# The last part of a conv, Mamba and graph-attention kernel: five chunks of gathered slots in place of four, TensorE sums the products of three of them

## The chip, the cores and the metric

The kernel runs on one core of one Trainium2 chip. The metric is device time in microseconds (us), lower is better. A core has five engines that run their own instruction streams in order and meet at semaphores: TensorE (PE: matmuls; its weight loads are shown as PEld), VectorE (DVE), ScalarE (ACT), GpSimd (POOL), and SyncE (SP), which here only issues DMAs. PE, DVE and ACT reach PSUM, the matmul result memory, with 8 banks of 512 f32 for each of 128 partitions.

## The reference

A residual block on x of shape (8, 16, 16, 64): a deformable convolution, then a bidirectional Mamba layer, then the part that matters here, a graph-attention router over 2048 nodes with a mixture of four small experts. Its core:

```python
h = (x_flat @ W_gat).reshape(M, HEADS, NUM_EXPERTS)       # 4 heads, 4 experts
e = leaky_relu(a_src[src] + a_dst[dst], negative_slope=0.2)
e_max = segment_max(e, dst)
ee = exp(e - e_max[dst])
denom = segment_sum(ee, dst)
agg = segment_sum(h[src] * (ee / denom[dst])[:, :, None], dst)   # softmax-weighted sum of neighbour rows
scores = layernorm(agg + b_gat).reshape(M, HEADS, NUM_EXPERTS).mean(1)
topk_s, topk_i = top_k(scores, 2); w = softmax(topk_s)
out = sum over experts of gate[e] * (gelu(x @ W1[e] + b1[e]) @ W2[e] + b2[e])
```

## The kernel before, in words

Node n sits on partition n // 16 at place j = n % 16 (`NPO` = 16). The edges that count have been sorted earlier into `W` = 56 slots for each partition: a slot is one source row, needed by one of the partition's 16 nodes. `pen` holds 0 where a slot belongs to node j and a large negative number elsewhere, so each slot is computed for all 16 nodes and the exponential makes the wrong ones zero.

The last part starts when the table `node_rows` (20 numbers for each node: 16 of h, 4 of a_src) is in DRAM. Then four streams run side by side:

- POOL gathers, one indirect DMA for each of the 56 slots (L620), into `nb`; slot w counts up the semaphore `nb_in{c}` of its chunk c.
- DVE runs the online softmax over chunks of slots, given by `W_AT` (four chunks of 14). For one chunk of w slots: copy the rows so that slots are innermost (L1838), add a_dst and `pen` (L1839), take the maximum over the slots (L1840), five small steps on the running maximum (L1841 to L1844), leaky relu and subtraction (L1736, L1846), then signal `e_in`. ACT takes two exponentials: of `g1`, the factor by which the old sums shrink (L1245), and of the chunk (L1247, into PSUM banks 2 and 3). DVE scales `den` and `acc` (L1848, L1849), sums the exponentials (L1851, L1852), multiplies them with h, one instruction for each head, into `prod` (L1855: 4 instructions of 64w elements), sums `prod` over the slots (L1857: 256w elements) and adds the result to `acc` (L1858). Each step waits for the one before.
- The eight expert passes (two halves of the tokens by four experts; number n = 0 to 7). For each one PE multiplies with W1 into PSUM banks 6 and 7 (L1009, inline in the loop), ACT takes the gelu (`hidden(n)`, L1215), and PE multiplies with W2 (`expert_out(n)`, L996). The W1 product of pass n+1 stands on PE ahead of `expert_out(n)` and waits for the gelu of pass n, since both use banks 6 and 7. After pass 3 ACT copies the first half out of PSUM (`experts_read`, L1223), and PE waits for it before it writes the bias of the second half (L985).
- On ACT the passes are placed by hand between the exponentials: `EARLY` = 2 passes first, then passes up to `MIDDLE` = 5, and from there one pass behind the exponentials of each chunk. A change between gelu and exponential costs an ACT_TABLE_LOAD.

After the last chunk DVE normalises `acc`, makes the layernorm, the top-2 gate (L1860 to L1883), and combines the experts, with POOL's help; three DMAs write the output. Nothing of other engines' work is left by then but two small ACT steps.

PE executes in program order: what stands behind `expert_out(7)` runs only after it.

Of the kernel before, what the change touches and what calls it, by code (L numbers as in the profile page):

```python
# [32 lines left out]
W = 56  # L33
# [14 lines left out]
ROW = HE + HEADS
# [48 lines left out]
def program(nc, a, out):  # L97
    with ExitStack() as ctx:
        def sb(name, shape, dt=F32):
            return ctx.enter_context(nc.sbuf_tensor(name, shape, dt))  # L100

        def sem(name):
            return ctx.enter_context(nc.semaphore(name))


        ps = ctx.enter_context(nc.psum_tensor("ps", [P, 8, 512], F32))

        def banks(lo, n, parts=P):
            return ps[0:parts, lo:lo + n, :].rearrange("p b n -> p (b n)")
# [15 lines left out]
        ident = sb("ident", [P, P])  # L125
# [162 lines left out]
        a_e, b_e = (ar(HEADS * NPO * W).rearrange("p (h j w) -> p h j w", h=HEADS, j=NPO) for _ in range(2))  # L288
# [6 lines left out]
        assert ar.top <= x1_at + T  # L295
        e_c = left_w.rearrange("p h j w -> p (h j w)")

        def chunk_products(wc):
            return prod[:, 0:HE * NPO * wc].rearrange("p (h x j w) -> p h x j w", h=HEADS, x=EXP, j=NPO)

        def chunk_exp(wc):
            return banks(2, 2)[:, 0:HEADS * NPO * wc].rearrange("p (h j w) -> p h j w", h=HEADS, j=NPO)

        def chunk_rows(wc):
            return nb_t[:, 0:ROW * wc].rearrange("p (r w) -> p r w", r=ROW)

        def chunk_weights(wc):
            return e_c[:, 0:HEADS * NPO * wc].rearrange("p (h j w) -> p h j w", h=HEADS, j=NPO)
        ar.top = x1_at + T
        prod = ar(HE * NPO * WC_MAX)  # L310
# [56 lines left out]
            dtw_psum dtw_ready sp_relu sp_abs sp_exp sp_ln dt_ready uu_ready nega_ready diag_ready  # L367
            own_ready base_psum base_read pay_ready ell_psum idx_ready left_psum left_count left_known
            ell_read look_read rows_kept rows_out c_in0 c_in1 c_in2 c_in3 bx_in b_psum b_made bt_psum bt_ready ut_psum ut_ready ub_ready ub_put bx_ready bx_put da_ready scan_ready last_ready g_ready g_used da_zero yg_ready
            fold_in fold_const fold_psum fold_ready rest_t_psum rest_t_ready b2_ready t2_psum stats2 t2_ready v_ready vt_psum vt_ready h_psum h_ready tab_out last_in nb_in0 nb_in1 nb_in2 nb_in3 e_in exp_ready  # L370
            hid_psum hid_ready eo_psum eo_read gate_ready
            left_step pause_step left_idx_ready left_row_in left_out left_in left_e left_exp late_ready out_ready out2_ready out_done""".split()
        s = {n: sem(n) for n in names}
# [108 lines left out]
        def _(g):  # L482
# [152 lines left out]
        def _(pe):  # L635
# [352 lines left out]
            def expert_out(n):  # L988
                h, e = n // EXP, n % EXP
                if e == 0:  # L990
                    expert_bias(h)
                pe.wait_ge(s["hid_ready"], n + 1)
                for jl in range(8):
                    o = 256 * (jl % 2) + C * e
                    at = 512 * (jl % 2) + P * (jl // 2)
                    m = pe.matmul(ps[:, 4 * (jl // 4) + (jl % 4) // 2, o:o + C], hid[n % 2][:, at:at + P], w2[:, e, :],  # L996
                                  start=False, stop=True, skip_group_check=True)
                m.then_inc(s["eo_psum"], 1)
# [13 lines left out]
                    expert_out(n - 1)  # L1012
            expert_out(2 * EXP - 1)


        @block.scalar
        def _(act):
            f = act.activation
            k = Link(act, s["act_step"])
# [106 lines left out]
            cols = [slice(HALF * hf, HALF * hf + HALF) for hf in range(2)]  # L1126
# [51 lines left out]
            for n in range(STATES):  # L1178
# [21 lines left out]
                m = 1 if n == 0 else n + 2  # L1200
# [9 lines left out]
            def hidden(n):  # L1210
                h, e = n // EXP, n % EXP
                act.wait_ge(s["hid_psum"], n + 1)
                if n >= 2:
                    act.wait_ge(s["eo_psum"], n - 1)
                f(hid[n % 2], banks(6, 2), ACT.Gelu, bias=b1[:, e:e + 1]).then_inc(s["hid_ready"], 1)  # L1215
                if e == 0 and h:
                    experts_read()

            def experts_read():
                act.wait_ge(s["eo_psum"], EXP)  # L1220
                for hf in range(2):
                    j0 = 4 * hf
                    f(eo[:, j0:j0 + 4].rearrange("p j e c -> p (j e c)"), banks(4 * hf, 2), ACT.Copy).then_inc(s["eo_read"], 1)  # L1223
# [18 lines left out]
            for c in range(WCH):  # L1242

                act.wait_ge(s["e_in"], c + 2)
                f(g1[:], g1[:], ACT.Exp).then_inc(s["exp_ready"], 1)  # L1245
                e_w = chunk_weights(W_AT[c + 1] - W_AT[c])
                f(chunk_exp(W_AT[c + 1] - W_AT[c]), e_w, ACT.Exp).then_inc(s["exp_ready"], 1)  # L1247
                if MIDDLE + c < 2 * EXP:
                    hidden(MIDDLE + c)
            act.wait_ge(s["ln_var"], 10)  # L1250
            f(gs[:, 4, :], gs[:, 3, :], ACT.Sqrt).then_inc(s["ln_std"], 1)
            act.wait_ge(s["ln_var"], 11)
# [4 lines left out]
        def _(v):  # L1257
            k = Link(v, s["dve_step"])

            def bc(ap, axis, n):  # L1260
                shape = list(ap.unsqueeze(axis).shape)
                shape[axis] = n
                return ap.unsqueeze(axis).to_broadcast(shape)

            tt, ts, stt = v.tensor_tensor, v.tensor_scalar, v.scalar_tensor_tensor
# [372 lines left out]
            for hf in range(2):  # L1638
                cols = slice(HALF * hf, HALF * hf + HALF)
# [95 lines left out]
            def lrelu(dst, src):  # L1735
                return stt(out=dst, in0=src, scalar=0.2, in1=src, op0=ALU.mult, op1=ALU.max)  # L1736
# [28 lines left out]
            def flat(x):  # L1765
                return x.rearrange("p h j w -> p (h j) w")
# [66 lines left out]
            for c in range(WCH):  # L1833

                ww, wc = slice(W_AT[c], W_AT[c + 1]), W_AT[c + 1] - W_AT[c]
                e_w, p_w, x_w, n_w = chunk_weights(wc), chunk_products(wc), chunk_exp(wc), chunk_rows(wc)
                v.wait_ge(s[f"nb_in{c}"], 16 * wc)
                k(v.tensor_copy(n_w, nb[:, ww, :].rearrange("p w r -> p r w")))  # L1838
                k(tt(e_w, a_e[:, :, :, ww], bc(n_w[:, HE:ROW], 2, NPO), ALU.add))  # L1839
                k(v.tensor_reduce(out=mx[:], in_=e_w, axis=AX, op=ALU.max))  # L1840
                k(tt(amax[:], amax[:], mx[:], ALU.max))  # L1841
                k(lrelu(mx[:], amax[:]))
                k(tt(g1[:], mcur[:], mx[:], ALU.subtract))
                k.go(v.tensor_copy(mcur[:], mx[:]))  # L1844
                k(lrelu(flat(e_w), flat(e_w)))
                tt(flat(e_w), flat(e_w), bc(mc2, 2, wc), ALU.subtract).then_inc(s["e_in"], 1)  # L1846
                v.wait_ge(s["exp_ready"], 2 * c + 3)
                k.go(tt(den[:], den[:], g1[:], ALU.mult))  # L1848
                k(tt(acc[:], acc[:], bc(g1[:], 2, EXP), ALU.mult))  # L1849
                v.wait_ge(s["exp_ready"], 2 * c + 4)  # L1850
                k(v.tensor_reduce(out=mx[:], in_=x_w, axis=AX, op=ALU.add))  # L1851
                k.go(tt(den[:], den[:], mx[:], ALU.add))  # L1852
                for h in range(HEADS):

                    k.go(tt(p_w[:, h], bc(x_w[:, h], 1, EXP), bc(n_w[:, EXP * h:EXP * h + EXP], 2, NPO), ALU.mult))  # L1855
                k.wait()
# [104 lines left out]
```

## Time and profile before

| | us |
|---|---|
| median of 3 runs (641.54 to 641.96) | 641.64 |
| the profiled execution | 641.78 |
| its span, first to last instruction | 640.0 |
| outside the span | 1.78 |
| DVE busy | 516.4 (81%) |
| PE busy | 500.6 (78%) |
| first chunk's first DVE instruction (L1838) starts at | 542.99 |
| the instruction behind the last chunk (L1860) starts at | 618.22 |

The page shows the span in 40 slices of 16 us; the part that the change touches fills the slices 34 to 39. Times in the rows are from the start of the span. PE's f32 matmul shows as two records, each with its own weight load.

### The profile page before, as it was taken

The page shows a single profiled execution, that of the slowest core. Times are in us where ns is not written, and L with a number is a line of the kernel's source. Part 1 is how long each engine was busy: PE and PEld are TensorE (multiplying, and loading weights), DVE is VectorE, ACT ScalarE, POOL GpSimd, SP SyncE. Part 2 cuts the span into 40 slices and gives each one's busy share as a digit, 9 for nine tenths or more (in the row PEclk, how much of TensorE's full clock was granted, in tenths as well). Part 3 has the DMA queues.
Part 4 walks back from the last instruction along what each step waited for, and adds up shares of the span by engine and source line. Part 5 has one row for each costly group of instructions (what it writes and reads, how often), then busy time and mean ns, then how long its engine had stood idle before and what let it go on. Part 6 is the DMA issues. An engine that isn't in the chain of part 4 may idle for free.

```text
span 640.0 us, 7578 instructions
## 1 busy us (share of the span) xinstructions
PE 500.6 (78%) x2779; PEld 329.5 (51%) x2779; DVE 516.4 (81%) x820; ACT 294.7 (46%) x487; POOL 329.1 (51%) x189
## 2 busy tenths in 40 slices
PE   2896989987993998978789898899999979943200
PEld 2255878876982894424535344355544545722200
DVE  4999996997499343379496999999999885499997
ACT  2441413515132035778866768668758313522210
POOL 5253161455054000044586888889889627777103
PEclk9796578987697599988598999999999995555555
DMA  7410000000000001030263656646646200011000
GB/s 205 104 38 1 1 1 3 2 10 1 1 1 8 2 9 47 22 126 18 65 203 121 221 163 210 203 164 208 219 165 215 80 14 9 8 9 8 3 1 33
DMA packets 28439, 46.70 MB, mean 73 GB/s; under 512 B 16016, under 2 KB 18352, under 8 KB 28080
## 3 DMA queue, kind: packets, MB, share of 16 engines
q1 hardware_dynamic: 26608, 45.63, 22.2%
q0 software_dynamic: 1792, 0.58, 1.5%
q8 instruction: 22, 0.36, 0.2%
q14 instruction: 17, 0.14, 0.1%
HBM read 44.42 MB, written 1.77 MB: 72 GB/s over the span
## 4 chain that ended last, share of the span: by engine, by line
DVE 47%; PE 34%; ACT 10%; issue 4%; POOL 3%; DMA 1%; DVEq 0%; SPq 0%; POOLq 0%; ACTq 0%
DVE arena L1669 11%; PE ps L691 7%; PE ps L883 6%; POOL arena L574 3%; DVE arena L1444 3%; DVE ps L1657 3%; PE ps L713 3%; DVE arena L1855 3%; DVE g L1857 2%; DVE arena L1459 2%; PE ps L996 2%; PE ps L739 2%; PE ps L857 2%; PE ps L1009 2%; DVE arena L1490 1%
## 5 line engine op out<-in xcount | busy, mean ns | idle before, releaser
L1669 DVE TENSOR_TENSOR_SCAN arena<-arena,ps 128x1024 f32<-128x1024 f32 x64 | 143.5, 2275 | 19.3 <-ACT arena L1188 11.1
L574 POOL TENSOR_TENSOR arena<-arena 128x1024 f32<-128x1024 f32 x48 | 113.1, 2363 | 34.9 <-DVE arena L1669 21.0
L883 PE MATMUL ps<-arena,ident 128*128 128x512 f32 x256 | 123.4, 605 | 0.5
L548 POOL TENSOR_TENSOR arena<-arena 128x1536 f32<-128x1536 f32 (+2 forms) x16 | 65.6, 4106 | 108.6 <-DVE arena L1348 57.6
L1188 ACT ACTIVATE arena<-arena,neg_a 128x1020 f32<-128x1020 f32 x64 | 72.8, 1143 | 46.4 <-DVE arena L1669 44.1
L691 PE MATMUL ps<-arena 128*128 128x64 f32 x576 | 81.0, 311 | 12.5 <-DVE x_tok L1376 12.5
L691 PEld LDWEIGHTS ps<-arena 128*128 128x128 f32 x576 | 80.2, 227 | 13.0 <-issue 12.9
L620 POOL DMA_INDIRECT arena<-node_rows,src_idx x56 | 55.7, 995 | 31.3 <-issue 16.8
L883 PEld LDWEIGHTS ps<-arena,ident 128*128 128x128 f32 x256 | 47.2, 194 | 42.5 <-issue 33.6
L1070 ACT ACTIVATE arena<-ps 128x768 f32<-128x768 f32 x48 | 37.2, 809 | 48.5 <-PE ps L739 48.5
L1173 ACT ACTIVATE arena<-arena,b_col 128x128 f32<-128x128 f32 x192 | 58.4, 386 | 0.0
L1053 ACT ACTIVATE arena<-ps 128x288 f32<-128x288 f32 x32 | 13.1, 410 | 89.2 <-PE ps L676 50.1
L739 PE MATMUL ps<-ident,arena 128*128 128x128 f32 x288 | 43.5, 303 | 6.8 <-DVE arena L1459 6.2
L739 PEld LDWEIGHTS ps<-ident,arena 128*128 128x128 f32 x288 | 35.4, 155 | 18.4 <-ACT arena L1070 7.0
L578 POOL TENSOR_TENSOR arena<-arena 32x2048 bf16<-32x2048 f32 x2 | 8.1, 4073 | 67.8 <-DVE arena L1620 67.8
L1657 DVE TENSOR_TENSOR ps<-arena,ps 128x1024 f32<-128x1024 f32 x32 | 38.7, 1209 | 1.1 <-PE ps L850 1.0
L996 PEld LDWEIGHTS ps<-w,arena 128*128 128x128 f32 x128 | 28.2, 331 | 19.5 <-ACT arena L1215 11.5
L996 PE MATMUL ps<-w,arena 128*128 128x64 f32 x128 | 29.1, 422 | 11.1 <-ACT arena L1215 11.1
L574 POOL TENSOR_TENSOR arena<-arena,cs 128x1024 f32<-128x1024 f32 x15 | 35.5, 2365 | 1.3 <-PE ps L883 0.2
L676 PE MATMUL ps<-w_cv,arena 64*128 64x288 f32 x64 | 28.6, 534 | 7.4 <-ACT arena L1053 7.4
L850 PE MATMUL ps<-arena,sel 96*128 96x512 bf16 x64 | 19.8, 391 | 14.9 <-DVE arena L1669 12.3
L874 PEld LDWEIGHTS ps<-ident,arena 128*128 128x128 f32 x192 | 23.1, 152 | 16.1 <-issue 11.1
(354 smaller groups left out, 840.8 us busy)
## 6 DMA issues: line engine op xcount, KB each, us to landing
arena<-state_rows SPq DMA_DIRECT2D x56, 512.0 KB, 4.4
cs<-state_rows SPq DMA_DIRECT2D x16, 512.0 KB, 4.4
arena<-dram_edges SPq DMA_DIRECT2D x2, 1024.0 KB, 8.8
arena<-dram_x SPq DMA_DIRECT2D x2, 512.0 KB, 4.5
arena<-node_rows,src_idx POOLq DMA_INDIRECT x56, 2.7
x_tok<-dram_x SPq DMA_DIRECT2D x1, 512.0 KB, 11.1
res_scratch<-x_tok SPq DMA_DIRECT2D x4, 128.0 KB, 2.0
arena<-res_scratch SPq DMA_DIRECT2D x1, 512.0 KB, 3.4
```

The lines of the kernel that those rows point to most:

```text
L548: g.tensor_tensor(s_buf[i % 2][:, kk], wy[:, i, kk].unsqueeze(3).to_broadcast([P, nk, HEIGHT, WIDTH]), wx[:, i, kk].unsqueeze(2).to_broadc ...
L574: g.tensor_tensor(gg[n % 2], hh[n % 2], cs[n % GROUP], ALU.mult).then_inc(s["g_ready"], 1)
L620: g.indirect_dma_start(out=nb[:, w, :], out_offset=None, in_=tab_d, in_offset=bass.IndirectOffsetOnAxis(ap=src_idx[:, w:w + 1], axis=0)).t ...
L691: m = pe.matmul(o, s_t[i % 2][:, 2 * t + tau, :], xk[b % 2][:, tau, C * t:C * t + C], start=(t == 0 and tau == 0), stop=(t == K2 - 1 and t ...
L739: m = pe.transpose(ps[:, 2 * (n % 2) + v // 4, (v % 4) * P:(v % 4) * P + P], s_rows[i % 2][:, t // 2, (t % 2) * P:(t % 2) * P + P], ident[:])
L883: m = pe.matmul(ps[:, 4 + q, :], ident[:], gg[n % 2][:, 512 * q:512 * q + 512], start=False, stop=True, skip_group_check=True)
L996: m = pe.matmul(ps[:, 4 * (jl // 4) + (jl % 4) // 2, o:o + C], hid[n % 2][:, at:at + P], w2[:, e, :], start=False, stop=True, skip_group_c ...
L1070: f(s_t[i % 2][:, 6 * q:6 * q + 6, :].rearrange("p n q -> p (n q)"), banks(2 * (n % 2), 2)[:, 0:6 * P], ACT.Copy).then_inc(s["st_ready"], 1)
L1173: m = f(ub[a % 2][:, P * q:P * q + P], u_tok[blk][:, P * q:P * q + P], ACT.Copy, scale=b_col[blk // 2][:, (blk % 2) * (HALF // P) + q, n % ...
L1188: f(da[n % 2].rearrange("p (b s) -> p b s", s=SEQ)[:, :, lo:lo + SEQ - 1], dtv[d][:, c0:c0 + HALF].rearrange("p (b s) -> p b s", s=SEQ)[:, ...
L1657: tt(b, uu[d][:, c0:c0 + HALF], b, ALU.mult).then_inc(s["b_made"], 1)
L1669: v.tensor_tensor_scan(o, x0, x1, 0.0, ALU.mult, ALU.add).then_inc(s["scan_ready"], 1)
```

## The change

The slots are divided as 16, 14, 12, 8 and 6 (`W_AT`). The products of chunks 1, 2 and 3 (the middle three) are no longer summed by DVE: behind all expert passes PE gets one f32 matmul for each slot, with the identity as weights and that slot's 256 products as moving operand, which all accumulate in one PSUM bank. A slot's 256 products don't lie together: slots are innermost, so the operand steps by 14, 12 or 8 f32. DVE adds the bank to `acc` in the next chunk, ahead of that chunk's scaling (L1861), and waits there for `sum_psum`. Chunks 1 and 3 write their products into `b_e`, the others into `prod`. ACT's passes are placed anew: one pass fewer ahead of the first chunk (`MIDDLE` 3), passes 3, 4 and 5 behind chunk 0, passes 6 and 7 behind chunk 1.

```diff
-W_AT = (0, 14, 28, 42, W)
+W_AT = (0, 16, 30, 42, 50, W)
+PE_CHUNKS = (1, 2, 3)
+HIDDEN_AFTER = ((3, 4, 5), (6, 7), (), (), ())
...
-EARLY, MIDDLE = 2, 5
+EARLY, MIDDLE = 2, 3
...
             expert_out(2 * EXP - 1)
+            for m, c in enumerate(PE_CHUNKS):
+                wc = W_AT[c + 1] - W_AT[c]
+                cols = chunk_products(wc, c % 2).rearrange("p h x j w -> p (h x j) w")
+                pe.wait_ge(s["prod_ready"], m + 1)
+                for w in range(wc):
+                    mm = pe.matmul(ps[:, 6 + c % 2, 0:HE * NPO], ident[:], cols[:, :, w], start=(w == 0), stop=(w == wc - 1))
+                mm.then_inc(s["sum_psum"], 1)
...
-                if MIDDLE + c < 2 * EXP:
-                    hidden(MIDDLE + c)
+                for n in HIDDEN_AFTER[c]:
+                    hidden(n)
...
                 k.go(tt(den[:], den[:], g1[:], ALU.mult))
+                if c - 1 in PE_CHUNKS:
+                    v.wait_ge(s["sum_psum"], PE_CHUNKS.index(c - 1) + 1)
+                    k(tt(acc[:], acc[:], ps[:, 6 + (c - 1) % 2, 0:HE * NPO].rearrange("p (h x j) -> p h x j", h=HEADS, x=EXP), ALU.add))
                 k(tt(acc[:], acc[:], bc(g1[:], 2, EXP), ALU.mult))
...
                 for h in range(HEADS):
-                    k.go(tt(p_w[:, h], bc(x_w[:, h], 1, EXP), bc(n_w[:, EXP * h:EXP * h + EXP], 2, NPO), ALU.mult))
+                    m = tt(p_w[:, h], bc(x_w[:, h], 1, EXP), bc(n_w[:, EXP * h:EXP * h + EXP], 2, NPO), ALU.mult)
+                    if h == HEADS - 1 and c in PE_CHUNKS:
+                        m.then_inc(s["prod_ready"], 1)
+                    else:
+                        k.go(m)
                 k.wait()
-                k(v.tensor_reduce(out=g4[:], in_=p_w, axis=AX, op=ALU.add))
-                k(tt(acc[:], acc[:], g4[:], ALU.add))
+                if c in PE_CHUNKS:
+                    v.wait_ge(s["prod_ready"], PE_CHUNKS.index(c) + 1)
+                else:
+                    k(v.tensor_reduce(out=g4[:], in_=p_w, axis=AX, op=ALU.add))
+                    k(tt(acc[:], acc[:], g4[:], ALU.add))
```

DVE, from the middle of a chunk to its end. Before, chunk 1 with 14 slots (`g` is the sum over the slots, `arena` the products):

```order
L1848 TENSOR_TENSOR den<-den,g 128x64 [waits exp_ready]
L1849 TENSOR_TENSOR acc<-acc,g 128x256
L1851 TENSOR_REDUCE mx<-ps 128x64 [waits exp_ready,dve_step]
L1852 TENSOR_TENSOR den<-den,mx 128x64 [waits dve_step]
L1855 TENSOR_TENSOR arena<-ps,arena 128x896 x4
L1857 TENSOR_REDUCE g<-arena 128x256 [waits dve_step]
L1858 TENSOR_TENSOR acc<-acc,g 128x256 [waits dve_step]
L1838 COPY arena<-arena 128x280 [waits nb_in2,dve_step]
```

and now the first chunk that adds PE's sum, chunk 2 with 12 slots, from the end of chunk 1 on:

```order
L1867 TENSOR_TENSOR arena<-ps,arena 128x896 x4
L1848 COPY arena<-arena 128x240 [waits nb_in2,prod_ready,dve_step]
...
L1856 TENSOR_TENSOR arena<-arena,mcur 128x768 [waits dve_step]
L1858 TENSOR_TENSOR den<-den,g 128x64 [waits exp_ready]
L1861 TENSOR_TENSOR acc<-acc,ps 128x256 [waits sum_psum]
L1862 TENSOR_TENSOR acc<-acc,g 128x256 [waits dve_step]
L1864 TENSOR_REDUCE mx<-ps 128x64 [waits exp_ready,dve_step]
```

The reduction and the addition behind the products are gone from chunk 1, and an addition with a wait for PE stands in front of chunk 2's scaling. The order on PE, at its end, was before

```order
L996 MATMUL ps<-w,arena 128x64 [waits hid_ready]
L996 MATMUL ps<-w,arena 128x64 x7
L1009 MATMUL ps<-arena,w 128x512 [waits hid_ready]
L1009 MATMUL ps<-arena,w 128x512
L996 MATMUL ps<-w,arena 128x64 [waits hid_ready]
L996 MATMUL ps<-w,arena 128x64 x7
L996 MATMUL ps<-w,arena 128x64 [waits hid_ready]
L996 MATMUL ps<-w,arena 128x64 x7
```

and now goes on behind the last expert pass (L998 is `expert_out`, `ident` the weights):

```order
L998 MATMUL ps<-w,arena 128x64 [waits hid_ready]
L998 MATMUL ps<-w,arena 128x64 x7
L1022 MATMUL ps<-arena,ident 128x256 [waits prod_ready]
L1022 MATMUL ps<-arena,ident 128x256 x13
L1022 MATMUL ps<-arena,ident 128x256 [waits prod_ready]
L1022 MATMUL ps<-arena,ident 128x256 x11
L1022 MATMUL ps<-arena,ident 128x256 [waits prod_ready]
L1022 MATMUL ps<-arena,ident 128x256 x7
```

Here 34 matmuls came in behind everything PE had. On ACT the passes (L1225) stand now like this around the exponentials (L1255, L1257) of chunks 0 and 1:

```order
L1225 ACTIVATE arena<-ps,b 128x1024 [waits hid_psum]
L1255 ACT_TABLE_LOAD
L1255 ACTIVATE g<-g 128x64 [waits e_in]
L1257 ACTIVATE ps<-arena 128x1024
L1225 ACT_TABLE_LOAD [waits eo_psum]
L1225 ACTIVATE arena<-ps,b 128x1024 [waits hid_psum]
L1225 ACTIVATE arena<-ps,b 128x1024 [waits eo_psum,hid_psum]
L1233 ACTIVATE arena<-ps 128x1024 [waits eo_psum]
L1233 ACTIVATE arena<-ps 128x1024
L1225 ACTIVATE arena<-ps,b 128x1024 [waits eo_psum,hid_psum]
L1255 ACT_TABLE_LOAD
L1255 ACTIVATE g<-g 128x64 [waits e_in]
```

Three passes and the two copies moved from ahead of chunk 0's exponentials, or from behind later chunks, to the place between chunks 0 and 1.

## Rows read from the trace of the kernel before

**Rows 1.** The page: granted PE clock in 40 slices, in tenths of full speed.
```profile
PEclk9796578987697599988598999999999995555555
```

**Rows 2.** Stretch: us, busy of PE, PEld, DVE, ACT, POOL (x instructions), PEclk, DMA share, GB/s.
```profile
594.00:620.00 26.00, 3.68 (x16) 3.49 (x16) 24.77 (x29) 3.66 (x5) 0.94 (x1) 0.50 0.02 1
```

**Rows 3.** DVE timeline, chunks 0 and 2: start, us, line, operation [idle before, releaser].
```profile
542.99 0.43 DVE L1838 COPY arena<-arena 128x280 f32<-128x280 f32 x1 [6.22 <-DMA arena<-node_rows,src_idx]
...
557.29 0.22 DVE L1848 TENSOR_TENSOR den<-den,g 128x64 f32<-128x64 f32 x1 [8.50 <-ACT g L1245]
...
584.70 0.43 DVE L1838 COPY arena<-arena 128x280 f32<-128x280 f32 x1
...
589.41 1.09 DVE L1846 TENSOR_TENSOR arena<-arena,mcur 128x896 f32<-128x896 f32 x1
...
590.97 0.42 DVE L1849 TENSOR_TENSOR acc<-acc,g 128x256 f32<-128x256 f32 x1
591.71 1.09 DVE L1851 TENSOR_REDUCE mx<-ps 128x64 f32<-128x896 f32 x1 [0.32 <-ACT ps L1247]
...
597.09 3.89 DVE L1857 TENSOR_REDUCE g<-arena 128x256 f32<-128x3584 f32 x1
...
601.46 0.42 DVE L1838 COPY arena<-arena 128x280 f32<-128x280 f32 x1
...
618.22 0.19 DVE L1860 TENSOR_SCALAR den<-den 128x64 f32<-128x64 f32 x1
```

**Rows 4.** POOL timeline: the gathers of the 14th, 16th and 42nd slot.
```profile
539.60 0.94 POOL L620 DMA_INDIRECT arena<-node_rows,src_idx  x1 [0.30 <-issue]
...
542.10 0.94 POOL L620 DMA_INDIRECT arena<-node_rows,src_idx  x1 [0.30 <-issue]
...
576.23 0.94 POOL L620 DMA_INDIRECT arena<-node_rows,src_idx  x1 [0.30 <-issue]
```

**Rows 5.** ACT timeline: copies out of PSUM, a table, the chunk's exponential, a gelu.
```profile
553.76 1.94 ACT L1223 ACTIVATE arena<-ps 128x1024 f32<-128x1024 f32 x2 [2.48 <-PE ps L996]
555.71 1.28 ACT L1245 ACT_TABLE_LOAD   x1
...
557.17 0.90 ACT L1247 ACTIVATE ps<-arena 128x896 f32<-128x896 f32 x1
...
559.39 1.11 ACT L1215 ACTIVATE arena<-ps,b 128x1024 f32<-128x1024 f32 x1
```

**Rows 6.** PE timeline: expert passes; L1009 is W1, L996 is W2, L985 the bias.
```profile
542.42 2.08 PE L1009 MATMUL ps<-arena,w 64*128 64x512 f32 x4
544.43 3.67 PE L996 MATMUL ps<-w,arena 128*128 128x64 f32 x16
548.04 2.08 PE L1009 MATMUL ps<-arena,w 64*128 64x512 f32 x4
...
555.75 1.89 PE L985 MATMUL ps<-arena,sel 96*128 96x512 bf16 x4
557.43 3.51 PE L996 MATMUL ps<-w,arena 128*128 128x64 f32 x16
```

**Rows 7.** PEld timeline, granted clock 0.50: f32 matmuls of 512 contiguous columns, back to back.
```profile
308.79 0.34 PEld L890 LDWEIGHTS ps<-arena,diag_d 128*128 128x128 f32 x1 [0.52 <-issue]
309.64 0.34 PEld L890 LDWEIGHTS ps<-arena,diag_d 128*128 128x128 f32 x1 [0.52 <-issue]
```

**Rows 8.** PE timeline, all at clock 1.00: 512 contiguous columns (L883); strided weights (L904).
```profile
507.10 0.96 PE L904 MATMUL ps<-o_w,arena 128*128 128x84 f32 x4
507.90 0.49 PE L899 MATMUL ps<-hrow,arena 128*128 128x168 f32 x2
...
509.02 3.64 PE L883 MATMUL ps<-arena,ident 128*128 128x512 f32 x8
```

**Rows 9.** PE timeline: two like groups of 512-column matmuls, the first after idle.
```profile
279.67 5.13 PE L829 MATMUL ps<-arena,xp_w 128*96 128x512 f32 x8 [4.49 <-ACT arena L1136]
284.64 3.60 PE L833 MATMUL ps<-arena,dt_w 128*128 128x512 f32 x8
```

More of the change, by code:

```diff
@@ L296, in program, with chunk_products @@
         e_c = left_w.rearrange("p h j w -> p (h j w)")
-        def chunk_products(wc):
-            return prod[:, 0:HE * NPO * wc].rearrange("p (h x j w) -> p h x j w", h=HEADS, x=EXP, j=NPO)
+        def chunk_products(wc, other):
+            return (b_e.rearrange("p h j w -> p (h j w)") if other else prod)[:, 0:HE * NPO * wc].rearrange("p (h x j w) -> p h x j w", h=HEADS, x=EXP, j=NPO)
         def chunk_exp(wc):
@@ L369, in program @@
             ell_read look_read rows_kept rows_out c_in0 c_in1 c_in2 c_in3 bx_in b_psum b_made bt_psum bt_ready ut_psum ut_ready ub_ready ub_put bx_ready bx_put da_ready scan_ready last_ready g_ready g_used da_zero yg_ready
-            fold_in fold_const fold_psum fold_ready rest_t_psum rest_t_ready b2_ready t2_psum stats2 t2_ready v_ready vt_psum vt_ready h_psum h_ready tab_out last_in nb_in0 nb_in1 nb_in2 nb_in3 e_in exp_ready
+            fold_in fold_const fold_psum fold_ready rest_t_psum rest_t_ready b2_ready t2_psum stats2 t2_ready v_ready vt_psum vt_ready h_psum h_ready tab_out last_in nb_in0 nb_in1 nb_in2 nb_in3 nb_in4 prod_ready sum_psum e_in exp_ready
             hid_psum hid_ready eo_psum eo_read gate_ready
@@ L1835, in _ @@
                 ww, wc = slice(W_AT[c], W_AT[c + 1]), W_AT[c + 1] - W_AT[c]
-                e_w, p_w, x_w, n_w = chunk_weights(wc), chunk_products(wc), chunk_exp(wc), chunk_rows(wc)
+                e_w, p_w, x_w, n_w = chunk_weights(wc), chunk_products(wc, c % 2 if c in PE_CHUNKS else 0), chunk_exp(wc), chunk_rows(wc)
                 v.wait_ge(s[f"nb_in{c}"], 16 * wc)
```

## The prediction, made before the changed kernel was run

> **What bounds the kernel now.** I read the page first, then the timelines of the last part, engine by engine, since the change touches nothing ahead of it. Behind the gathers this part is a chain on DVE: in the 26 us from 594 on DVE is busy for 24.77 and PE for 3.68 [rows 2]. DVE starts the first chunk at 542.99, when the 14th gather has landed, then stands 8.50 us because ACT still has gelus ahead of the exponentials, and from 557.29 it runs with almost no gap to the end of the last chunk, 618.22 [rows 3]. One chunk of 14 slots takes 601.46 - 584.70 = 16.76 us. PE's granted clock is 0.5 (1.2 GHz) in all of the last slices, although PE is nearly always busy until about 566 [rows 1]. PE's idle time behind that is what the change wants to use.
>
> **A chunk in pieces** (14 slots, from [rows 3]). (a) copy to the end of the subtraction: 589.41 + 1.09 - 584.70 = 5.80. (b) from there to the scaling of `acc`: 590.97 - 590.50 = 0.47. (c) scaling and the wait for the exponential: 591.71 - 590.97 = 0.74. (d) sum of the exponentials and products: 597.09 - 591.71 = 5.38. (e) the reduction of the products, 3.89 long and 3.92 with the gap behind it, and (f) adding it, 0.45: together 601.46 - 597.09 = 4.37. Sum 16.76. DVE's speed: 3584 elements take 3.89 us and 896 take 1.09, so 960 elements in a us. By it a slot costs in (a) 20 + 4 x 64 elements, 0.2875 us; in (d) 5 x 64, 0.333; in (e) 256, 0.267.
>
> **What DVE saves.** Chunks 1 to 3 lose (e) and (f); the addition comes back one chunk later, in front of the scaling, where (c) becomes two steps of 0.46, 0.92 in place of 0.74 (the exponential is done by then). One more chunk adds its fixed share. By these pieces, without any wait for PE:
> - Chunk 0 (16 slots) starts when the 16th gather is in. The 14th ended at 540.54 and DVE started 2.45 later [rows 3, 4]; the 16th ends at 543.04, so DVE starts at 545.49. 6.37 + 0.47 + 0.84 + 6.05 + 4.45 + 0.45 = 18.63, to 564.12. The 8.50 us wait for ACT is gone: only gelu 2 stands ahead, and (a) ends at 551.87.
> - Chunk 1 (14): 564.12 + 5.80 + 0.47 + 0.74 + 5.38 = 576.51.
> - Chunk 2 needs the 42nd gather, which ends at 577.17 [rows 4]; with 2.45 more DVE starts at 579.62, 3.1 us idle. (a) 5.22 and (b) 0.47: it wants chunk 1's sum at 585.3.
> Going on without a wait for PE, chunk 2 takes 5.22 + 0.47 + 0.92 + 4.71 = 11.32, chunk 3 (8 slots) 4.07 + 0.47 + 0.92 + 3.38 = 8.84, chunk 4 (6 slots) 3.50 + 0.47 + 0.92 + 2.71 + 1.79 + 0.45 = 9.84, and the chain would end at 609.6, which is 8.6 us ahead of 618.22. This is the most that the change can give.
>
> **When PE can start its sums.** The sums stand behind `expert_out(7)`, so the experts decide. Per pass PE needs 544.43 - 542.42 = 2.01 for W1 and 548.04 - 544.43 = 3.61 for W2, and 557.43 - 555.75 = 1.68 for a bias [rows 6]. ACT: table 1.28, gelu 1.11, two copies 1.94 [rows 5].
> - W2 of pass 2 ends at 548.04 as before; the W1 product of pass 4 waits for gelu 3, and that stands behind chunk 0's exponentials: 551.87 + 0.04, then 1.16 for both exponentials (0.90 for 896 elements, 1.0 for 1024), 1.28 table, 1.11 gelu: 555.5. PE stands 7.5 us.
> - W1 of pass 4 to 557.56, W2 of pass 3 to 561.2; ACT's copies 561.3 to 563.2; bias to 564.95.
> - From here PE is the limit (each gelu is done earlier): W2 of 4, W1 of 6, W2 of 5, W1 of 7, W2 of 6, W2 of 7: 564.95 + 4 x 3.61 + 2 x 2.01 = 583.4.
> So chunk 1's sum, whose products are ready at 576.5, starts at 583.4, 1.9 us before DVE wants its result.
>
> **The price of one slot on PE, p.** Not in the trace as such: an f32 matmul of 256 columns, the moving operand stepping 8 to 14 f32, weights hidden. Two records of 256 columns, so as much as one record of 512.
> - Below: 512 contiguous columns at clock 1.00 take 3.64 / 8 = 0.455 [rows 8].
> - At clock 0.50 the same takes 309.64 - 308.79 = 0.85 [rows 7].
> - The step: L904 reads weights every 16th f32, at clock 1.00, in (507.90 - 507.10) / 4 = 0.20 for a record [rows 8]. Contiguous weights took 3.61 / 16 = 0.226 at half clock [rows 6], so 0.113 at full clock. A stepped read is 0.20 / 128 = 1.56 ns for each column where a contiguous one is below 0.9; 2 x 256 columns then take 0.80, even at full clock. At half clock the matmul itself needs 0.85, and the read hides in it.
> - Above: if step and clock multiply, 0.85 x 0.20 / 0.113 = 1.5.
> I take p = 0.80: nearest rows for the read, and close to the half-clock price, so that the clock hardly matters.
> The Trainium skill (Advanced Engine Details and Errata, section Memory Cachelines) says that reads from SBUF are at full speed while they stay in one 16-byte line, and that one line for each access pays a penalty. The step here, 32 to 56 bytes, is past it; the page has no price. By it p is above the contiguous 0.455 even when the clock is full, as L904 shows for weights; without it p could be 0.455. The end would be at 626.6 by the one and near 619.4 by the other (rival 1).
>
> **The sum.**
> - Sum 1 ends at 583.4 + 14p = 594.6. DVE wanted it at 585.3 and stands 9.3 us. Behind the waiting addition stand all of DVE's remaining steps, so ACT and PE wait with it.
> - From there 0.05 + 0.92 + (d) for 12 slots 4.71 = 5.68: chunk 2's products at 600.3. Sum 2 ends 12p later, 609.9. Chunk 3's own first part, (a) for 8 slots 4.07 + 0.47, hides in it, 5.06 us of waiting are left.
> - 0.05 + 0.92 + 3.38 = 4.35: products at 614.2. Sum 3 ends 8p later, 620.6; chunk 4's first part 3.97 hides in it.
> - 0.05 + 0.92 + (d) 2.71 + (e) 1.79 + (f) 0.45 = 5.92: 626.6.
> In one formula: end = 583.4 + 34p + 5.68 + 4.35 + 5.92 = 599.35 + 34p. Against 618.22 this is 8.3 us later for p = 0.80. Break-even is p = 0.555. The three sums lie on the path one after the other, since DVE has only the first part of one chunk to do while PE works; DVE's 3.9 us of reduction for 14 slots became 11.2 on PE. All that comes behind 618.22 shifts, unchanged. Profiled time 641.78 + 8.3 = 650.1; the median of the runs is 0.14 below the profiled one, no difference here. Forecast **650.1 us**, p from 0.72 to 0.95 gives 647.4 to 655.2.
>
> **Rivals.**
> 1. The step costs nothing and the clock rises soon after each sum starts. A like group after 4.49 us idle took 5.13 where 3.60 is the full-clock time, 1.53 more [rows 9]. Sum 1: 583.4 + 14 x 0.455 + 1.53 = 591.3; the others likewise 5.46 + 1.53 and 3.64 + 1.53. 599.35 + 15.5 + 4.6 = 619.4, so 643.0; with PEld's spacing as the price (half of [rows 7], 0.427) 642.0. For it: sums of 7 to 12 us keep PE fully busy. Against: L904, and that the clock stayed at 0.5 through some 30 us of busy PE before [rows 1].
> 2. Faster: as 1, but the clock is full from the first sum on, or PE reaches the sums with it risen. p = 0.43 to 0.455 throughout: sum 3 (3.6) then hides in chunk 4's first part (3.97), end about 583.4 + 26 x 0.44 + 5.68 + 4.35 + 3.97 + 5.87 = 614.7, so 638.3. This decides from p below 0.555 and needs PE's idle stretches of 5.7 and 4.3 us between the sums not to lower the clock, and a free step.
> 3. Step and clock multiply, p 1.1 to 1.5: 599.35 + 37 to 51, so 660 to 674. Against: a read that is slower than the array should hide in the array's slower clock.
> 4. The move of the passes doesn't do what it says, so chunk 0's exponentials still wait. By the order only gelu 2 is ahead of them, and it ended at 540.05 by the pattern of before; it would cost nothing anyway, since PE, not DVE, sets the end.
>
> **Chances.** Forecast case 0.62; rival 1 0.15; rival 2 0.11; rival 3 0.10; others 0.02. The range of 8 in 10 takes in the forecast case and most of rival 1, and part of what lies just above: 641.5 to 657.0. A measurement of this kernel tells about 0.2% (1.3 us) from no change. Faster 0.12 (rival 2 and the rest), within it 0.10 (rival 1's lower half), slower 0.78.
>
> **What would show it.** Right: DVE's L1861 waits for PE three times, by about 9, 5 and 2.5 us; L1022 x28 ends about 11 us after it starts; chunk 0's L1848 no longer waits 8.5 us; a short wait for the gather ahead of chunk 2. Wrong: records of L1022 spaced by 0.2 us (p near 0.45) with PEclk at 1.0 in that stretch, or L998 ending well ahead of 583, or L1861 without a wait. A PE clock of 1.0 with spacing near 0.4 would say that the step sets the price; 0.5 with 0.43 leaves step and clock undivided.

## The result, and the profile after

| | before | changed | ratio |
|---|---|---|---|
| median of the timed runs, us | 641.75 (641.54 to 641.96) | 653.72 (653.32 to 654.92) | 1.0188, 95% interval 1.0172 to 1.0204 |
| the profiled execution, us | 641.78 | 653.32 | |
| its span, us | 640.0 | 651.6 | |
| DVE busy in it, us | 516.4 | 510.5 | |
| the step behind the last chunk starts at | 618.22 | 629.75 | |

The changed kernel is 12.0 us, 1.9%, slower. All of it lies ahead of the step behind the last chunk: that step moved by 11.53, the span by 11.6. The forecast was 650.1, with a range of 641.5 to 657.0.

Two profiled executions don't reach this part at the same time, even where the programs ahead of it are alike. POOL's first gather, which nothing in the change touches, started at 522.72 before and at 523.31 in the changed kernel:

```profile
522.72 1.16 POOL L620 DMA_INDIRECT arena<-node_rows,src_idx  x1 [14.54 <-DMA node_rows<-hrow]
```

```profile
523.31 1.16 POOL L622 DMA_INDIRECT arena<-node_rows,src_idx  x1 [14.54 <-DMA node_rows<-hrow]
```

So 0.6 of the 11.53 us is a later start, and 10.9 (95.50 against 106.44 from the first gather to the step behind the last chunk) belong to the part itself. In the runs below the first gather started between 522.28 and 524.52; where times of two profiled executions are compared to better than 2 us, they are counted from it.

DVE has less to do than before and is later. Its timeline in the changed kernel (start, us, line and operation, idle time before with its releaser), where [rows 3] stood for the kernel before:

```profile
544.99 0.49 DVE L1848 COPY arena<-arena 128x320 f32<-128x320 f32 x1 [7.65 <-DMA arena<-node_rows,src_idx]
...
551.72 0.23 DVE L1858 TENSOR_TENSOR den<-den,g 128x64 f32<-128x64 f32 x1 [0.32 <-ACT g L1255]
...
563.77 0.44 DVE L1848 COPY arena<-arena 128x280 f32<-128x280 f32 x1
...
580.27 0.37 DVE L1848 COPY arena<-arena 128x240 f32<-128x240 f32 x1 [4.15 <-DMA arena<-node_rows,src_idx]
...
595.03 0.42 DVE L1861 TENSOR_TENSOR acc<-acc,ps 128x256 f32<-128x256 f32 x1 [8.99 <-PE ps L1022]
...
600.71 0.30 DVE L1848 COPY arena<-arena 128x160 f32<-128x160 f32 x1
...
611.78 0.42 DVE L1861 TENSOR_TENSOR acc<-acc,ps 128x256 f32<-128x256 f32 x1 [6.45 <-PE ps L1022]
...
616.13 0.27 DVE L1848 COPY arena<-arena 128x120 f32<-128x120 f32 x1
...
623.89 0.42 DVE L1861 TENSOR_TENSOR acc<-acc,ps 128x256 f32<-128x256 f32 x1 [3.70 <-PE ps L1022]
...
629.75 0.19 DVE L1879 TENSOR_SCALAR den<-den 128x64 f32<-128x64 f32 x1
```

The 8.50 us wait for ACT of [rows 3] is gone (L1858 waits 0.32 in chunk 0): two passes, 3 and 4, and the two copies have left the place ahead of chunk 0's exponentials (`MIDDLE` went from 5 to 3, not one pass but two), while pass 5 stood behind chunk 0 before as well. In its place stand three waits for PE's sums at L1861, 8.99 + 6.45 + 3.70 = 19.1 us, and 4.15 for the 42nd gather ahead of chunk 2. PE's timeline shows why, where [rows 6] stood:

```profile
575.54 7.09 PE L998 MATMUL ps<-w,arena 128*128 128x64 f32 x32
582.42 12.57 PE L1022 MATMUL ps<-arena,ident 128*128 128x256 f32 x28
600.67 11.07 PE L1022 MATMUL ps<-arena,ident 128*128 128x256 f32 x24 [5.69 <-DVE arena L1867]
616.10 7.76 PE L1022 MATMUL ps<-arena,ident 128*128 128x256 f32 x16 [4.35 <-DVE arena L1867]
```

The W2 products of passes 6 and 7 end just as sum 1 begins, 6.3 us behind the last product of chunk 1 (DVE's L1867 ended at 576.12). Then PE and DVE take turns: PE idles 5.69 and 4.35 us while DVE makes the next products, DVE idles while PE sums them. Stretches of PE in the changed kernel (us, busy, granted clock, DMA share, GB/s), and the spacing of the weight loads in them, one for each record:

```profile
584.00:588.00 4.00, 4.00 (x11) 0.62 0.16 7
588.00:592.00 4.00, 4.00 (x10) 1.00 0.18 8
596.00:600.00 4.00, 0.00 (x0) 0.66 0.12 5
600.00:604.00 4.00, 3.33 (x8) 0.50 0.00 0
604.00:608.00 4.00, 4.00 (x11) 0.98 0.00 0
616.00:620.00 4.00, 3.90 (x9) 0.50 0.00 0
```

```profile
588.23 0.21 PEld L1022 LDWEIGHTS ps<-arena,ident 128*128 128x128 f32 x1 [0.23 <-issue]
588.67 0.21 PEld L1022 LDWEIGHTS ps<-arena,ident 128*128 128x128 f32 x1 [0.23 <-issue]
...
604.87 0.21 PEld L1022 LDWEIGHTS ps<-arena,ident 128*128 128x128 f32 x1 [0.24 <-issue]
605.31 0.21 PEld L1022 LDWEIGHTS ps<-arena,ident 128*128 128x128 f32 x1 [0.24 <-issue]
...
617.66 0.31 PEld L1022 LDWEIGHTS ps<-arena,ident 128*128 128x128 f32 x1 [0.16 <-issue]
618.12 0.31 PEld L1022 LDWEIGHTS ps<-arena,ident 128*128 128x128 f32 x1 [0.15 <-issue]
```

The clock rose to 1.00 within each sum and fell again in the idle stretches. The spacing of the records did not follow it: 0.44 us at clock 1.00 in sum 1 and 0.44 to 0.45 in sum 2, 0.46 at clock 0.50 in sum 3 and still 0.46 in its last records, at 1.00. Contiguous columns at clock 1.00 would have given about 0.23, an estimate (half a record of 512 in [rows 8]).

### The profile page after: what moved, and what is told of

Its sections match the earlier page's. It is cut to its first block and busy times, and to the rows that moved or that the text cites. A ratio compares the mean times of both kernels' runs of the same rounds, so it can differ in the third digit from the quotient of the medians.

```text
span 651.6 us, 7732 instructions
## 1 busy us (share of the span) xinstructions
PE 531.6 (82%) x2847; PEld 346.5 (53%) x2847; DVE 510.5 (78%) x836; ACT 292.6 (45%) x487; POOL 328.1 (50%) x189
## 5 line engine op out<-in xcount | busy, mean ns | idle before, releaser
L1022 PE MATMUL ps<-arena,ident 128*128 128x256 f32 x68 | 31.4, 632 | 10.0 <-DVE arena L1867 10.0
L998 PEld LDWEIGHTS ps<-w,arena 128*128 128x128 f32 x128 | 28.2, 331 | 8.2 <-issue 7.5
## 6 DMA issues: line engine op xcount, KB each, us to landing
x_tok<-dram_x SPq DMA_DIRECT2D x1, 512.0 KB, 10.9
```

Of the source, the lines that this page charges most:

```text
L1022: mm = pe.matmul(ps[:, 6 + c % 2, 0:HE * NPO], ident[:], cols[:, :, w], start=(w == 0), stop=(w == wc - 1))
```

## The experiments

Two statements were to be told apart from others: that each sum is on the path in full, because PE comes late to it and DVE asks early for it; and that the step between the elements that PE reads sets the price of a sum, not PE's clock. Ratios are to the kernel before, on the same chip. The changed kernel itself ran only beside its own kernel before (641.75); in the other sets, on other chips, the kernel before took 642.76, 642.05 and 641.80. A difference in us to the changed kernel, or between runs of different sets, therefore carries about 1 us of doubt.

**DVE sums everything, the rest as changed.** This takes PE's sums away and keeps the five chunks and the passes' new places.

```diff
-PE_CHUNKS = (1, 2, 3)
+PE_CHUNKS = ()
```

> The changed kernel with PE_CHUNKS empty: the five chunks and the new places of the expert passes stay, DVE sums all products itself. Theory (PE's sums stand in series on the path, the chunks and the passes are harmless): DVE waits for PE nowhere. Chunk 0 as in the changed kernel to 563.8, chunk 1 16.8 us, chunk 2 14.9, chunk 3 11.1, chunk 4 9.3, so the step behind the last chunk starts near 615.8 in place of 629.75: about 639.3 us, 14 us below the changed kernel and 2.4 below the kernel before. Rival (the smaller chunks or the moved passes cost time themselves): the end stays at 620 or later and the time at or above 642.

Measured: 639.52 us (ratio 0.9961, 0.9948 to 0.9973). The DVE timeline of this run:

```profile
580.41 0.37 DVE L1848 COPY arena<-arena 128x240 f32<-128x240 f32 x1
...
595.27 0.30 DVE L1848 COPY arena<-arena 128x160 f32<-128x160 f32 x1
...
615.81 0.20 DVE L1879 TENSOR_SCALAR den<-den 128x64 f32<-128x64 f32 x1
```

Chunk 2 with 12 slots took 14.86 us here with DVE's own sum; in the changed kernel 600.71 - 580.27 = 20.44 without it. DVE waits for PE nowhere. The sums on PE cost 14.2 us against the same program without them (13.8 from the first gather), as forecast, and the other half of the change gains: 3.2 us by the medians of this set, 2.8 in the profiled executions from the first gather. The rows show one thing more. Chunk 2 starts at 580.41 here and at 580.27 in the changed kernel. What DVE saved by not summing chunk 1 went into the 4.15 us wait for the 42nd gather, so that PE's first sum could gain nothing, however fast it was.

**The slot outermost.** The products of the three chunks are laid out so that PE reads 256 contiguous f32 for a slot; DVE writes with a step instead.

```diff
-    cols = chunk_products(wc, c % 2).rearrange("p h x j w -> p (h x j) w")
+    cols = (b_e.rearrange("p h j w -> p (h j w)") if c % 2 else prod)[:, 0:HE * NPO * wc].rearrange("p (w n) -> p n w", w=wc)
...
+            if outer:
+                return flat_p.rearrange("p (w h x j) -> p h x j w", h=HEADS, x=EXP, j=NPO)
```

> The changed kernel with the products of the three middle chunks laid out with the slot outermost, so that PE reads 256 contiguous f32 for a slot; DVE writes them with a step of 256 f32. Theory (the read step sets PE's price of 0.44 us for a 256-column record at full clock): records 0.427 apart at half clock and 0.22 at full clock, the three sums take about 7.7, 7.0 and 5.7 us in place of 12.6, 11.1 and 7.8, and the time falls by up to 11 us, to about 642.3, less what DVE's stepped write costs (L1867 took 1.09 us for 896 elements). Rival (a f32 matmul of 256 columns costs 0.44 us a record whatever it reads): record spacing and sums stay, 653 us or more.

Measured: 646.91 us (1.0075, 1.0051 to 1.0099). PE's rows of this run (L1025 is the sum, L1870 the products):

```profile
581.76 8.55 PE L1025 MATMUL ps<-arena,ident 128*128 128x256 f32 x28
597.75 8.25 PE L1025 MATMUL ps<-arena,ident 128*128 128x256 f32 x24 [7.44 <-DVE arena L1870]
611.47 6.49 PE L1025 MATMUL ps<-arena,ident 128*128 128x256 f32 x16 [5.46 <-DVE arena L1870]
```

PE (us, busy, granted clock, DMA share, GB/s) in sum 1 and late in sum 2, and then the products on DVE:

```profile
582.00:586.00 4.00, 4.00 (x10) 0.50 0.20 9
604.00:606.00 2.00, 2.00 (x10) 1.00 0.00 0
```

```profile
571.43 6.26 DVE L1870 TENSOR_TENSOR arena<-ps,arena 128x896 f32<-128x896 f32 x4
...
592.40 5.30 DVE L1870 TENSOR_TENSOR arena<-ps,arena 128x768 f32<-128x768 f32 x4
```

The sums fell from 12.57, 11.07 and 7.76 to 8.55, 8.25 and 6.49, together 8.1 us less. So the read step was a good part of the price. The four product instructions of 14 slots grew from 4.07 to 6.26 us, those of 12 from 3.54 to 5.30, those of 8 from 2.48 to 3.59: a write with a step of 256 f32 costs DVE about half as much again. Of that, 2.9 us in chunks 2 and 3 are on the path, which leaves 5.2; the step behind the last chunk stood 5.2 earlier from the first gather (101.24 against 106.44; the median is 6.8 less, across chips). The rival, that a record of this form costs 0.44 whatever it reads, is out: ten contiguous records took 2 us at full clock. I had expected 11 us less without the write's share; each sum runs longer at half clock than I had allowed. There ten records took 4 us, little less than with the step, so that contiguous columns gain only once the clock has risen.

**Sum 1 ahead of two W2 products.** Only PE's order is changed.

```diff
+            pe.wait_ge(s["hid_ready"], 2 * EXP)
+            slot_sum(0)
+            expert_out(2 * EXP - 2)
+            slot_sum(1)
+            expert_out(2 * EXP - 1)
+            slot_sum(2)
```

> The changed kernel with only PE's order changed: sum 1 stands ahead of the W2 products of pass 6, sum 2 behind them and ahead of those of pass 7, sum 3 last. Theory (sum 1 starts late because it stands behind the expert passes, and every microsecond of it is on the path): sum 1 starts at about 576.9 in place of 582.4, the W2 products fit into PE's two idle stretches of 5.7 and 4.35 us, and the time falls by 5.5 to 5.8 us, to about 647.6. Rival (DVE's own chain or the gathers bound the part, the wait is only their shadow): no change, 653.3.

Measured: 648.81 us (1.0105, 1.0081 to 1.0128), 4.9 less than the changed kernel. PE's rows of this run (L1011 is the sum here):

```profile
578.04 12.63 PE L1011 MATMUL ps<-arena,ident 128*128 128x256 f32 x28 [1.22 <-ACT arena L1231]
590.49 1.91 PE L998 MATMUL ps<-w,arena 128*128 128x64 f32 x16
596.36 11.07 PE L1011 MATMUL ps<-arena,ident 128*128 128x256 f32 x24 [3.95 <-DVE arena L1873]
607.25 1.91 PE L998 MATMUL ps<-w,arena 128*128 128x64 f32 x16
611.78 7.65 PE L1011 MATMUL ps<-arena,ident 128*128 128x256 f32 x16 [2.62 <-DVE arena L1873]
```

Sum 1 started 4.4 us earlier by the rows, but this execution reached its first gather 1.2 later (524.52 for 523.31): from there sum 1 began 5.6 earlier and the step behind the last chunk, at 625.34, came 5.6 earlier. That is the forecast of 5.5 to 5.8. The W2 products took 1.91 us in the clock that the sum had raised, where they took about 3.6 before, and fitted into the idle stretches:

```profile
590.00:593.00 3.00, 2.41 (x18) 1.00 0.20 9
```

So the wait at the first sum is on the path, one for one.

**PE's clock kept up between the sums.** Dummy bf16 matmuls ahead of the waits for the second and third set of products; their results are read by nobody.

```diff
+                if m:
+                    stream((0, 22, 16)[m], 6 + c % 2)
                 pe.wait_ge(s["prod_ready"], m + 1)
```

> The changed kernel with 22 and 16 bf16 matmuls of 512 columns, whose results nobody reads, on PE ahead of its waits for the products of the second and third summed chunk, so that PE's clock does not fall between the sums. Theory (the read step, not the clock, sets the price): PEclk at 1.0 through sums 2 and 3, record spacing still 0.44 to 0.46 us, time unchanged within 0.5 us (653.3). Rival (the half clock sets the price of a good part of each sum): sums 2 and 3 shorter by 1 to 3 us each, 648 to 651.

Measured: 653.21 us (1.0176, 1.0152 to 1.02), the changed kernel's time. Stretches of PE in this run, and the second and third sum (L1024):

```profile
600.00:604.00 4.00, 4.00 (x10) 1.00 0.00 0
616.00:620.00 4.00, 4.00 (x10) 1.00 0.00 0
```

```profile
599.74 10.97 PE L1024 MATMUL ps<-arena,ident 128*128 128x256 f32 x24 [0.93 <-DVE arena L1869]
...
615.05 7.62 PE L1024 MATMUL ps<-arena,ident 128*128 128x256 f32 x16 [0.89 <-DVE arena L1869]
```

With the clock at 1.00 throughout, sums 2 and 3 took 10.97 and 7.62 in place of 11.07 and 7.76. For a read with this step the clock is worth 0.1 us a sum. The rival, 1 to 3 us a sum, is out.

**Only the passes moved, in the kernel before.** Four chunks of 14, DVE sums.

```diff
-EARLY, MIDDLE = 2, 5
+EARLY, MIDDLE = 2, 3
+HIDDEN_AFTER = ((3, 4), (5, 6), (7,), ())
```

> The kernel before with nothing changed but ACT's expert passes: 3 ahead of the first chunk's exponentials, passes 3 and 4 behind chunk 0, 5 and 6 behind chunk 1, 7 behind chunk 2; four chunks of 14, DVE sums. Theory (what the run with DVE's sums gained over the kernel before comes from the wait of 8.5 us for ACT in chunk 0): that wait goes; chunk 3 then waits for the last gather and starts near 599.0 in place of 601.5, so about 2.5 us less, 639.2. Rival (the gain came from the small last chunks): chunk 3 starts as before, 641.7.

Measured: 638.24 us (0.9943, 0.9923 to 0.9963). DVE's first chunk, and its starts of chunks 1 to 3, in this run:

```profile
548.56 0.22 DVE L1849 TENSOR_TENSOR den<-den,g 128x64 f32<-128x64 f32 x1 [0.32 <-ACT g L1246]
...
560.68 0.49 DVE L1839 COPY arena<-arena 128x280 f32<-128x280 f32 x1 [1.52 <-DMA arena<-node_rows,src_idx]
...
579.75 0.43 DVE L1839 COPY arena<-arena 128x280 f32<-128x280 f32 x1 [2.29 <-DMA arena<-node_rows,src_idx]
...
599.00 0.42 DVE L1839 COPY arena<-arena 128x280 f32<-128x280 f32 x1 [2.52 <-DMA arena<-node_rows,src_idx]
...
615.76 0.19 DVE L1861 TENSOR_SCALAR den<-den 128x64 f32<-128x64 f32 x1
```

Chunk 3 starts at 599.00, as the theory had it, for 601.46 before. Nearly the whole gain of the run with DVE's sums is in the passes' places: from the first gather the step behind the last chunk comes 2.3 us earlier than before here and 2.8 there. The wait for ACT fell from 8.50 to 0.32, and what comes late next are the gathers: DVE, now early, waits 1.52, 2.29 and 2.52 us for them ahead of chunks 1, 2 and 3. So of 8.2 us that the passes' places gave, 6.3 went to the gathers.

**Five even chunks.** DVE sums; 12, 12, 11, 11, 10 slots; run twice, the second time beside the version further below.

```diff
-W_AT = (0, 16, 30, 42, 50, W)
-PE_CHUNKS = (1, 2, 3)
-HIDDEN_AFTER = ((3, 4, 5), (6, 7), (), (), ())
+W_AT = (0, 12, 24, 35, 46, W)
+PE_CHUNKS = ()
+HIDDEN_AFTER = ((3, 4), (5,), (6,), (7,), ())
```

> Chunks of 12, 12, 11, 11 and 10 slots, DVE sums all, passes 3 and 4 behind chunk 0, then one behind each of the next three. Theory (without PE's sums the gathers bound the part up to the last chunk): DVE starts chunk 0 near 540.8 and the last chunk, when the 56th gather is in, near 599.5; that one takes 3.7 + 10 x 0.937 = 13.1, end 612 to 613, 3 us ahead of the run with 16, 14, 12, 8, 6 (615.8): about 636.3. Rival (DVE alone bounds it, 5 x 3.7 + 56 x 0.937 = 71 us from its start): the same end from 540.8 would be 611.8, and no idle DVE ahead of the last chunk.

Measured: 636.94 us (0.9914, 0.9895 to 0.9933). The time is near the expected one, but for the rival's reason: ahead of the last chunk DVE is not idle (it starts at 600.60, the gathers end at 596.58), so DVE's own 71 us bound this version, from 542.02 to 613.62. Of these 71.6 us only 0.94, ahead of chunk 3, are a wait for a gather; the start at 542.02 is set by the 12th.

**The addition one step later.** The changed kernel, with DVE taking up PE's sum behind the next chunk's products.

```diff
-                if c - 1 in PE_CHUNKS:
-                    v.wait_ge(s["sum_psum"], PE_CHUNKS.index(c - 1) + 1)
-                    k(tt(acc[:], acc[:], ps[...], ALU.add))
...
                 k.wait()
+                if c - 1 in PE_CHUNKS:
+                    v.wait_ge(s["sum_psum"], PE_CHUNKS.index(c - 1) + 1)
+                    k(tt(g4[:], ps[...], bc(g1[:], 2, EXP), ALU.mult))
+                    k(tt(acc[:], acc[:], g4[:], ALU.add))
```

> The changed kernel with DVE's addition of PE's sum moved behind the next chunk's products: the sum is multiplied with that chunk's factor (one more step of 0.46 us) and then added. PE's order and price stay. Theory (each sum is on the path because DVE asks for it 5 us after the products it is made of): with the whole chunk between, DVE waits about 4.6 us for sum 1 (which starts at 582.4 for want of the expert passes), 2 us for sum 2 and none for sum 3; the step behind the last chunk moves from 629.75 to about 618.5, so 653.3 - 11.2 = about 642.0. Rival (PE's total work, not the place of the wait, bounds the end): less than 4 us gained.

Measured: 640.98 us (0.9976, 0.9964 to 0.9989), 12.7 less than the changed kernel; 12.6 in the profiled executions from the first gather, where 11.2 were forecast. DVE's waits and PE's sums in this run:

```profile
596.23 0.42 DVE L1872 TENSOR_TENSOR g<-ps,g 128x256 f32<-128x256 f32 x1 [3.66 <-PE ps L1022]
...
606.95 0.42 DVE L1872 TENSOR_TENSOR g<-ps,g 128x256 f32<-128x256 f32 x1 [1.47 <-PE ps L1022]
...
615.02 0.42 DVE L1872 TENSOR_TENSOR g<-ps,g 128x256 f32<-128x256 f32 x1
```

```profile
583.55 30.67 PE L1022 MATMUL ps<-arena,ident 128*128 128x256 f32 x68
```

PE does the same 68 records in 30.67 us without a gap, and DVE waits 3.66, 1.47 and nothing where it waited 8.99, 6.45 and 3.70. PE's work was not too much for the end; what cost the time was that DVE asked for each sum so soon. Even so this version isn't faster than DVE's own sums (639.52, 0.9961): 5.1 us of waiting for PE are left, and chunk 2 waits 4.29 for its gather.

**Six chunks.** 7, 10, 10, 9, 10, 10 slots, DVE sums, two passes ahead (`W_AT = (0, 7, 17, 27, 36, 46, W)`, `PE_CHUNKS = ()`, `MIDDLE` 2, one semaphore more).

> Chunks of 7, 10, 10, 9, 10 and 10 slots, DVE sums all, two passes ahead of the first chunk's exponentials, passes 2 and 3 behind chunk 0, then one behind each of the next four. Theory (the gathers bound it, so a sixth chunk's fixed 3.7 us hides in gather waits): end within 1 us of the five even chunks, 635.5 to 636.5. Rival (DVE bounds it): 3.7 us later than the five even chunks, less the earlier start of 4 us at most.

Measured: 637.94 us (0.9943, 0.9924 to 0.9962), 1.0 more than five chunks in the same set; no run of it came down to the expected 636.5 (the lowest is 637.04), so the theory failed. DVE never waited for a gather behind chunk 0: its six chunks took 74.5 us (540.95 to 615.45) where the five took 71.6, and it started 1.1 earlier. The sixth chunk's fixed share was paid for, as the rival says. That six chunks are slower than five is likely; the two intervals overlap.

**Two late sums on PE.** The addition one step later, with 13, 13, 12, 10 and 8 slots, and PE for chunks 2 and 3 alone.

```diff
-W_AT = (0, 16, 30, 42, 50, W)
-PE_CHUNKS = (1, 2, 3)
-HIDDEN_AFTER = ((3, 4, 5), (6, 7), (), (), ())
+W_AT = (0, 13, 26, 38, 48, W)
+PE_CHUNKS = (2, 3)
+HIDDEN_AFTER = ((3, 4), (5, 6), (7,), (), ())
```

> Chunks of 13, 13, 12, 10 and 8 slots, passes 3 and 4 behind chunk 0, 5 and 6 behind chunk 1, 7 behind chunk 2; PE sums only chunks 2 and 3, behind all expert passes, and DVE adds each sum behind the next chunk's products. Theory (a PE sum gains where it has a whole chunk to hide in): DVE saves 3.92 x 12/14 + 0.45 - 0.92 = 2.9 us in chunk 2 and 2.3 in chunk 3, waits for no sum by more than 1 us, and the last chunk of 8 slots starts when the last gather is in, near 599.5: end 612.1, 635.5 us, 1.5 less than the five even chunks with DVE's sums (636.9). Rival (PE's sums disturb more than they save, as a wait or as other cost): 637 or more.

> The kernel with five even chunks and DVE's sums once more, unchanged, on the chip of its neighbour in this pair. Every theory expects 636.9 again, within 0.6 us; it serves as the other side of that comparison.

Measured: 634.32 us (0.9891, 0.9872 to 0.991) against 635.82 (0.9914, 0.9897 to 0.9931) for the twin on the same chip. The 1.5 us are as forecast (1.6 in the profiled executions from the first gather); the two intervals overlap, so that this version is the better of the two is likely, not shown. That both beat the kernel before is shown. DVE's two waits at the sums are none and 0.32, but ahead of chunk 3 it waits for a gather:

```profile
589.08 0.36 DVE L1848 COPY arena<-arena 128x200 f32<-128x200 f32 x1 [2.78 <-DMA arena<-node_rows,src_idx]
...
598.67 0.41 DVE L1872 TENSOR_TENSOR g<-ps,g 128x256 f32<-128x256 f32 x1
...
608.23 0.42 DVE L1872 TENSOR_TENSOR g<-ps,g 128x256 f32<-128x256 f32 x1 [0.32 <-PE ps L1022]
```

These 2.78 us are nearly all of the 2.9 that chunk 2's sum was to save, so by these rows only the sum of chunk 3 gains. The twin also has other chunks and other places of the passes; the same division with DVE's sums wasn't run, so what PE's sums give by themselves is not shown.

## Why the prediction was right, and what it had wrong

**The chunk in pieces and DVE's saving: right.** Chunk 0 started at 544.99 (545.49 forecast) and chunk 1 at 563.77 (564.12); chunk 1's products were made at 576.12 (576.51). Chunk 2 waited for the 42nd gather and started at 580.27 (579.62). A part of the first agreement is luck: the execution came 0.6 later to its first gather, and chunk 0 began 1.4 us behind the end of the 16th gather's instruction (543.61), not the 2.45 taken from [rows 3, 4]. Behind each sum DVE needed 600.71 - 595.03 = 5.68 and 616.13 - 611.78 = 4.35 us, as worked out.

**When PE starts: right.** 582.42 for 583.4: gelu 3 ended 0.4 earlier, and three of the W2 groups took 3.44 us, not 3.61. The run with only PE's order changed shows that this start is on the path.

**Three sums in series: right.** Two runs carry it: without them the time fell by 14.2 us, and with the addition one step later by 12.7, with the same work on PE. The waits were 8.99, 6.45 and 3.70 us where 9.3, 5.1 and about 2.5 were forecast; the longer ones come from the price of a slot.

**The price of a slot: the term that was mis-sized.** I took 0.80 us. The sums took 12.57 / 14 = 0.90, 11.07 / 12 = 0.92 and 7.76 / 8 = 0.97, 31.4 us in all where the forecast had 27.2. The step that failed is the one from the weight loads of L904 in [rows 8] to the moving operand: 1.56 ns for each column there, but 0.439 / 256 = 1.71 ns measured in sum 1, and more for the smaller steps. The rest is what a sum adds once, from the last record's spacing to its end, some 0.3 us, which the formula left out. 4.2 us more in the sums less 1.0 for the earlier start of sum 1 are the 3.15 by which the step behind the last chunk missed 626.6 (2.6, if the 0.6 us of the later first gather is taken out of it). Over all 34 slots p was 0.92, inside the range of 0.72 to 0.95; only the sum of 8 slots lay above it. That the clock would hardly matter was right, and the dummy matmuls show it: what binds is the read.

**The rule of the Trainium skill** (Advanced Engine Details and Errata, section Memory Cachelines), that a read which goes to a new 16-byte line each time is penalised: the sums with contiguous reads were 8.1 us shorter, so this case agrees for PE, at full clock (0.20 us a record contiguous, 0.44 with the step). At half clock the two are nearly alike, 0.427 in [rows 7] and 0.44 to 0.46.

**Rivals.** A free step with a rising clock (643.0 or 638.3): the clock did rise in each sum, the step was not free. Step and clock multiplying (660 to 674): within sum 3 the spacing is 0.46 at half clock and 0.46 at full clock, so they don't multiply. The passes not doing what they say: chunk 0's wait of 8.50 us fell to 0.32.

**What was not seen.** The better half of the change: moving the passes alone is worth 3.8 us by the medians of that set (interval 2.4 to 4.9; 2.3 in the profiled executions from the first gather). The prediction took DVE's 8.50 us wait for ACT as gone, but had no figure for what that is worth alone; most of it turned into waits for gathers. Nor did it draw the lesson of its own 3.1 us of idling ahead of chunk 2: what DVE saves in chunk 1 can't be gained while chunk 2's last row is still on its way.

## What to carry to other kernels

Work that is handed to an idle engine must be asked for late: the three sums cost 14.2 us over DVE's own (653.72 against 639.52) when DVE asked for each in the middle of the next chunk, and 1.5 (640.98; across chips, 1.0 by the ratios) when it took each up behind the next chunk's products. Look first at what stands ahead of the new work in the helper's program, then at how soon the result is needed, and only then at how many us it takes. Ask too what the engine that is relieved waits for next: here it was a gather, and the time saved ahead of it was lost. When a change has two parts, run each alone; here one part was a gain that the other hid.

## What the runs showed of the hardware that was not expected

- PE's f32 matmul with a moving operand of 256 columns at a step of 14, 12 or 8 f32 has records 0.439, 0.447 and 0.46 us apart at granted clock 1.00; in sum 3 it is 0.46 at 0.50 too. Contiguous, ten records took 4 us at 0.50 and 2 us at 1.00. The smallest step was the slowest; why is open.
- DVE's f32 multiplication that writes with a step of 256 f32 took 6.26 / 4 = 1.57 us for 896 elements, against 1.02 for the same into consecutive places (4.07 / 4).
- The W2 products of a pass (16 records) took 3.6 us at half clock and 1.91 when they followed a sum that had raised the clock.
